# Splitting the expert weights on GpSimd under the attention stage, with all GpSimd constants built first

## What was changed

The low parts of the first four experts get a tile of their own, `WL`, whose first bytes also serve as the earlier `bigs`; those of the last four go to `KB`. GpSimd makes both parts: the eight rounded parts with the low parts of the first four right behind the FFN weight casts, and, after a wait for all score matmuls (`st_ps`, the readers of `KB`), the low parts of the last four. Only behind these comes the first `rstd_of`. ScalarE's eight copies in the waves are gone. All constants of GpSimd are built before its wait for `bo_ok`, in the same instructions as before.

```diff
-        bigs = sb("bigs", [HB, WD])
...
-        W13L = [(KB, QT)[e // NG][:, e % NG, :] for e in range(NE)]
+        NL = NE // 2
+        WL = sb("WL", [P, NL, 2 * EI], F32R)
+        W13L = [WL[:, e, :] if e < NL else KB[:, e - NL, :] for e in range(NE)]
+        bigs = WL[0:HB, :, :].bitcast(F32).rearrange("p e n -> p (e n)")[:, 0:WD]
...
-        assert pf + NB == NS and 4 + 2 * NE <= pf + 1
+        assert pf + NB == NS
...
             G.tensor_scalar(CN2[:, :], CP, -2.0, None, ALU.mult).then_inc(cn_ok, 1)
 
+            step.link(G.memset(WS[:, :, :], BIG))
+            step.link(G.memset(WS[0:1, 0, 0:1], 0.0))
...
+
+            for h in range(2):
+                step.link(G.iota(J4[32 * h:32 * (h + 1), :], pattern=[[4, W]], base=0, channel_multiplier=-4 * CB,
...
+            for g in range(2):
+                step.link(G.iota(JH[g * HP:(g + 1) * HP, :, :], pattern=[[4 * CB, NB], [2, 2]], base=1, channel_multiplier=4,
...
+            step.link(G.memset(hs[:, :], 0.0))
+            G.memset(BS[:, :, :], 0.0).then_inc(c_walk, 1)
+            G.iota(JE[:, :, :], pattern=[[0, QO], [1, NE]], base=0, channel_multiplier=0,
+                   allow_small_or_imprecise_dtypes=True).then_inc(c_route, 1)
+
             pool.wait_ge(bo_ok, 1)
             pool.wait_ge(xn_ok, Q)
             for h in range(2):
@@ -390,22 +427,15 @@
             G.tensor_copy(WU[:, :], wi[:, HID:2 * HID])
             G.tensor_copy(WDN[:, :, :].rearrange("p c d -> p (c d)"), wi[:, 2 * HID:3 * HID]).then_inc(wf_ok, 1)
 
-
-            step.link(G.memset(WS[:, :, :], BIG))
-            step.link(G.memset(WS[0:1, 0, 0:1], 0.0))
...
-
-            for h in range(2):
-                step.link(G.iota(J4[32 * h:32 * (h + 1), :], pattern=[[4, W]], base=0, channel_multiplier=-4 * CB,
...
-            step.link(G.memset(level[0:32, :], 1.0 / BIG))
-            step.link(G.memset(level[32:HB, :], -1.0 / BIG))
+            pool.wait_ge(ld_w13, 16)
+            pool.wait_ge(dpre, 16 * RW)
+            for e in range(NE):
+                step.link(G.tensor_copy(W13H[:, e, :], W13[:, e, :]))
+                if e < NL:
+                    G.tensor_tensor(W13L[e], W13[:, e, :], W13H[:, e, :].bitcast(F32), ALU.subtract).then_inc(w_lo, 1)
+            pool.wait_ge(st_ps, NC)
+            for e in range(NL, NE):
+                G.tensor_tensor(W13L[e], W13[:, e, :], W13H[:, e, :].bitcast(F32), ALU.subtract).then_inc(w_lo, 1)
...
             pool.wait_ge(x2_ok, 1)
             rstd_of(2, 0, half, pow2_ok)
-            for g in range(2):
-                step.link(G.iota(JH[g * HP:(g + 1) * HP, :, :], pattern=[[4 * CB, NB], [2, 2]], base=1, channel_multiplier=4,
...
-            G.memset(BS[:, :, :], 0.0).then_inc(c_walk, 1)
-            G.iota(JE[:, :, :], pattern=[[0, QO], [1, NE]], base=0, channel_multiplier=0,
-                   allow_small_or_imprecise_dtypes=True).then_inc(c_route, 1)
             pool.wait_ge(x2_ok, 2)
             rstd_of(2, half, Q, pow2_ok)
...
             own = XO[:, :, :].rearrange("p q d -> p (q d)")
             G.tensor_tensor(own, own, T1[:, 0:QO * D], ALU.add).then_inc(xo_ok, 1)
-            for e in range(NE):
-                pool.wait_ge(w_hi, e + 1)
-                G.tensor_tensor(W13L[e], W13[:, e, :], W13H[:, e, :].bitcast(F32), ALU.subtract).then_inc(w_lo, 1)
             pool.wait_ge(x3_ok, 1)
             rstd_of(3, 0, QO, pow3_ok)
...
                 if w >= pf:
                     turned_round(w)
-                elif w >= 4 and w % 2 == 0 and w < 4 + 2 * NE:
-
-                    act.wait_ge(ld_w13, 16)
-                    copy(W13H[:, w // 2 - 2, :], W13[:, w // 2 - 2, :]).then_inc(w_hi, 1)
```

More of the change, by code:

```diff
@@ L261, in build @@
              "at_ok", "at_ps", "ci_ok", "came_ps", "hit_ok", "b_ps", "bs_ok", "bT_ps", "pm_ok", "e_ps"))
-        (on2_ok, oxT_ps, oxT_sb, oxh_ok, oxl_ok, lg_ps, w_hi, w_lo, eg_ps, eu_ps, si_ok, ac_ok, y_ps, y_ok, st_out) = map(
-            sem, ("on2_ok", "oxT_ps", "oxT_sb", "oxh_ok", "oxl_ok", "lg_ps", "w_hi", "w_lo", "eg_ps", "eu_ps", "si_ok",
+        (on2_ok, oxT_ps, oxT_sb, oxh_ok, oxl_ok, lg_ps, w_lo, eg_ps, eu_ps, si_ok, ac_ok, y_ps, y_ok, st_out) = map(
+            sem, ("on2_ok", "oxT_ps", "oxT_sb", "oxh_ok", "oxl_ok", "lg_ps", "w_lo", "eg_ps", "eu_ps", "si_ok",
                   "ac_ok", "y_ps", "y_ok", "st_out"))
@@ L381, in _ @@
             G.tensor_scalar(CN2[:, :], CP, -2.0, None, ALU.mult).then_inc(cn_ok, 1)
-            pool.wait_ge(bo_ok, 1)
-            pool.wait_ge(xn_ok, Q)
-            for h in range(2):
[L386 to L391, removed]
             step.link(G.memset(WS[:, :, :], BIG))
@@ L408, in _ @@
             step.link(G.memset(level[32:HB, :], -1.0 / BIG))
[L410 to L419, removed]
             for g in range(2):
@@ L438, in _, with rstd_of @@
                    allow_small_or_imprecise_dtypes=True).then_inc(c_route, 1)
+            pool.wait_ge(bo_ok, 1)
+            pool.wait_ge(xn_ok, Q)
+            for h in range(2):
+                G.tensor_tensor(X[:, h * half:(h + 1) * half, :], X[:, h * half:(h + 1) * half, :],
+                                bc(BIASO[:, :].unsqueeze(1), [P, half, D]), ALU.add).then_inc(bo_add, 1)
+            pool.wait_ge(ld_ffn, 16)
+            G.tensor_copy(WG[:, :], wi[:, 0:HID])
+            G.tensor_copy(WU[:, :], wi[:, HID:2 * HID])
+            G.tensor_copy(WDN[:, :, :].rearrange("p c d -> p (c d)"), wi[:, 2 * HID:3 * HID]).then_inc(wf_ok, 1)
+            pool.wait_ge(ld_w13, 16)
[7 more added lines that the diff above has]
+                G.tensor_tensor(W13L[e], W13[:, e, :], W13H[:, e, :].bitcast(F32), ALU.subtract).then_inc(w_lo, 1)
+            def rstd_of(n, t0, t1, done):
+                step.link(G.tensor_scalar(std[:, n, t0:t1], mv[:, n, t0:t1, 1], LN_EPS, None, ALU.add))
+                G.tensor_tensor(rstd[:, n, t0:t1], std[:, n, t0:t1], less_half[:, 0:t1 - t0], ALU.pow).then_inc(done, 1)
+            for h in range(2):
+                pool.wait_ge(x1_ok, h + 1)
+                rstd_of(1, h * half, (h + 1) * half, pow_ok)
+            pool.wait_ge(x2_ok, 1)
+            rstd_of(2, 0, half, pow2_ok)
             pool.wait_ge(x2_ok, 2)
```

## What the kernel has to compute

```python
x = x + cross_attention(layernorm(x), ctx, ctx, mask, Wq..Wo, norms)   # 16 heads of 8
x = x + ffn(layernorm(x), w_gate, w_up, w_down)                        # int weights, hidden 384
x = x + align(ctx, layernorm(x))       # DTW: distances, cumulative cost, backtrack, expand
# last layer, 8 experts of 256:
logits = x @ gate_w.T
mult, sel = sparse_mixer_top2(logits, 0.01)
h1 = einsum('th,eih->eti', x, w1);  h3 = einsum('th,eih->eti', x, w3)
y  = einsum('eti,ehi->eth', silu(h1) * h3, w2)
x  = x + einsum('eth,te->th', y, dense_w)
```

## Where the time went without the edit

| what | value |
|---|---|
| measured time, median of 3 | 192.37 us (191.91 to 192.45) |
| span of the profiled execution, slowest core | 190.0 us |
| GpSimd busy | 75.7 us, 40% |
| VectorE busy | 119.2 us, 63% |
| TensorE matmul busy | 118.4 us, 62% |
| GpSimd cast of 128x384 (`WG`) | 0.50 us |
| GpSimd constants now moved: `WS` to `level`, `JH` to `JE` | 36.17 to 46.1 us, 61.93 to 64.95 us |

### Profiler output for the unedited kernel

One profiled execution on the slowest core, in us unless ns is written; L12 is line 12 of the kernel. 1 busy time (PEld: TensorE's weight loads), 2 busy tenths in 40 slices (PEclk: granted clock), 3 DMA queues, 4 the chain that ended last, 5 costly groups with the idle time before them and its releaser, 6 DMA issues.

```text
span 190.0 us, 2934 instructions; the slowest of 8 cores (186.1 to 190.0 us)
## 1 busy us (share of the span) xinstructions
PE 118.4 (62%) x938; PEld 92.3 (49%) x938; DVE 119.2 (63%) x460; ACT 72.4 (38%) x172; POOL 75.7 (40%) x167
## 2 busy tenths in 40 slices
PE   6489987887986788232233256545113336799993
PEld 2045774776975547222232245444011113399993
DVE  1424387522248447999999999984774444486553
ACT  3112353245361647676667766663000000122220
POOL 7820000996013514765566566659970000100000
PEclk9955599999999999755555555555555555769999
DMA  5989950000000000420000000000000000000000
GB/s 160 70 232 237 292 213 3 2 0 0 3 2 0 0 5 22 121 49 0 0 0 0 2 3 0 0 2 3 2 0 0 0 0 0 0 0 3 0 3 28
DMA packets 2556, 6.92 MB, mean 36 GB/s; under 512 B 511, under 2 KB 1772, under 8 KB 2284
## 3 DMA queue, kind: packets, MB, share of 16 engines
q1 hardware_dynamic: 2396, 6.47, 13.8%
q10 hardware_dynamic: 144, 0.26, 0.5%
HBM read 5.52 MB, written 1.21 MB: 35 GB/s over the span
## 4 chain that ended last, share of the span: by engine, by line
PE 38%; DVE 37%; issue 12%; ACT 5%; DMA 4%; SPq 1%; POOL 1%; POOLq 0%; DVEq 0%; ACTq 0%
PE PS L1045 35%; DVE PT L884 9%; DVE hit L942 8%; DVE MM L900 5%; DMA SM<-in_small_dram 4%; DVE WS L915 3%; DVE WS L905 2%; ACT QT L482 1%; DVE top L780 1%; PE PS L1145 1%; DVE bst L680 1%; DVE VX L729 1%; DVE XN L687 1%; ACT PT L611 1%; ACT KB L536 0%
## 5 line engine op out<-in xcount | busy, mean ns | idle before, releaser
L1045 PE MATMUL PS<-ident,PT 32*64 32x20 f32 x216 | 16.4, 268 | 23.0 <-DVE PT L884 23.0
L1045 PEld LDWEIGHTS PS<-ident,PT 32*64 32x64 f32 x216 | 14.5, 209 | 24.6 <-DVE WS L905 24.4
L1045 PE MATMUL PS<-idle 128*128 128x512 bf16 x59 | 23.2, 502 | 3.7 <-POOL idle L338 1.5
L942 DVE SCALAR_TENSOR_TENSOR hit<-JH,PS,FT 128x16 f32<-128x16 f32 x39 | 15.1, 387 | 11.9 <-PE PS L1045 11.9
L884 DVE TENSOR_TENSOR_SCAN PT<-SQ,PT,QN 64x64 f32<-64x64 f32 x52 | 21.9, 423 | 0.6 <-ACT SQ L634 0.5
L1045 PE MATMUL PS<-hs,blk 128*128 128x1 f16 x39 | 7.3, 187 | 19.2 <-DVE hit L942 19.2
L458 POOL TENSOR_TENSOR QN<-WS 64x128 f32<-64x128 f32 x27 | 10.6, 392 | 19.7 <-DVE WS L905 19.7
L905 DVE TENSOR_TENSOR_SCAN WS<-MM,WS,DP 64x64 f32<-64x64 f32 x44 | 16.7, 379 | 1.5
L412 POOL TENSOR_SCALAR std<-mv 128x2 f32<-128x2 f32 x5 | 1.2, 231 | 37.9 <-DVE mv L683 37.9
L482 ACT ACTIVATE XNT<-PS 128x256 f32<-128x256 f32 x5 | 1.9, 380 | 36.4 <-PE PS L1393 34.0
L629 ACT ACTIVATE QN<-QN,tiny 64x128 f32<-64x128 f32 x27 | 10.9, 403 | 11.5 <-POOL QN L458 11.5
(11 more groups left out here) (252 smaller groups left out, 313.8 us busy)
## 6 DMA issues: line engine op xcount, KB each, us to landing
MW<-in_moe_dram SPq DMA_DIRECT2D x1, 2048.0 KB, 14.0
MW<-in_moe_dram SPq DMA_DIRECT2D x1, 1028.0 KB, 15.2
cost_skewed<-bigs SPq DMA_DIRECT2D x2, 448.0 KB, 4.9
wi<-in_ffn_dram SPq DMA_DIRECT2D x1, 576.0 KB, 9.3
DP<-cost_skewed SPq DMA_DIRECT2D x1, 416.0 KB, 4.7
AW<-in_attn_dram ACTq DMA_DIRECT2D x1, 258.0 KB, 3.0
X<-in_x_dram SPq DMA_DIRECT2D x2, 128.0 KB, 3.5
CX<-in_ctx_dram SPq DMA_DIRECT2D x1, 243.5 KB, 3.6
```

Source lines behind the costliest of these rows:

```text
L942: V.scalar_tensor_tensor(hit[:, :, :], JH[:, :, :], came, bc(FT[:, i // RW:i // RW + NB, i % RW, i // RW].unsqueeze(2), [P, NB, 2]), ALU.i ...
L1045: return nc.tensor.matmul(o, l, r, start=start, stop=stop, **kw)
```

## On the chip

The edit cost 0.58% of the run time.

The changed kernel takes 193.28 us (median of 20 runs) against 192.31 us for the kernel before, measured beside it. The ratio is 1.0058, 95% interval 1.0032 to 1.0084: slower by 0.6%, about 1.1 us.

The account below looks back on a forecast made before the run. It took the path to be bound by VectorE and TensorE in program order, with GpSimd only holding them up: 192.4 - 5.5 + 5.0 + 0.3 = 192.2 us, plus 3.6 us for the low clock gives 195.8 us, range 192.0 to 198.3.

Parts of the forecast that it names:

- The gain in the walk: Path walk: eight `hit` steps wholly under GpSimd's subtractions each lose 0.69 us when these move away, 5.5 us gained.
- the prediction's way to a faster kernel: Clock holds through the gap, walk gains 5.7 us, slack absorbs some rstd delay: 191.5 us; faster by over 0.3%, chance 0.13.
- a half-covered first step: Path walk: the first step, partly under the subtractions, also speeds up, making the walk's full gain 5.7 us.
- Nothing from the ScalarE copies and the constants: Eight ScalarE copies and GpSimd's constants stood in slack; moving them gives nothing.
- The late rstd: FFN start: GpSimd's rstd waits behind four subtractions, from 51.87 to about 56.9 us; 5.0 us more, undiminished to the end.
- Contention under the attention: Copies and first four subtractions, some 10 us from 36.2 us on, end in time, with perhaps 0.3 us of contention.
- The clock: After TensorE's idle gap of about 5 us its clock halves through both FFN halves and costs, adding an estimated 3.6 us.
- The twelve down-projection matmuls: FFN on TensorE: 1.50 us at full clock, so 1.5 us more at half clock.

## Review

### Why the prediction was right in its direction and wrong in its size

The main cause of the outcome: GpSimd forms the FFN's first rstd in program order behind four weight subtractions that wait for the last score matmul. That opens a hole of 5.3 us on the path and brings TensorE's clock down behind it for 1.2 us more, together slightly more than the 5.5 us that the walk gains. With the four subtractions left out the kernel takes 186.4 us, 3% under the kernel before, where the changed one takes 193.3.

- **The gain in the walk, forecast 5.5 us: right.** The walk went from 26.0 to 20.5 us. With eight such subtractions put back beside it, it took 26.1 us and the kernel 199.5 us. The further 0.2 us that the prediction's way to a faster kernel took from a half-covered first step is not there: the first `hit` took 0.47 us in both kernels.
- **Nothing from the ScalarE copies and the constants: right.** The stretch of the waves is the same to 0.1 us with and without the copies. With the constants alone built first the time was 192.2 us, ratio 1.0003 (0.9977 to 1.0029).
- **The late rstd, forecast 5.0 us, with nothing to fill the hole: right**, 5.3 us measured. The subtractions began 0.15 us after the matmul that they wait for and took 4.93 us. With the rstd put ahead of them, the stretch from GpSimd's addition of the bias to the first rstd, 23.7 us in the changed kernel, was back at 18.4 us, and the kernel took 189.5 us.
- **Contention under the attention, forecast 0.3 us: it did not show.** Beside the copies and the first four subtractions VectorE mostly works from PSUM, or waits: its reductions of 128x616 elements from PSUM took 0.80 us in both kernels. Without the last four subtractions, but with all the others, it was 18.4 us from GpSimd's addition of the bias to the first rstd and 7.8 us from there to the second, as in the kernel before.
- **The clock, forecast to fall and to cost 3.6 us: the fall was right, the size was the step that failed.** The prediction took the clock as low through both FFN halves and the costs, and doubled the TensorE work there. It stayed low for the first half only. In the trace of the slowest core it was at 0.50 (1.2 GHz) from about 59 to 66 us and at 1.00 (2.4 GHz) through the rest of the FFN and the costs. The twelve down-projection matmuls, priced at 1.5 us more, took 1.50 us on every core, as before. What ran slow were the transposes, the last attention values and the twelve gate and up-projection matmuls (0.41 us each for 0.28). The stretch from the first rstd to the second took 9.7 us for 7.8, that is 2.0 us. With the hole filled with idle matmuls it took 7.7 us and the kernel 192.2 us, ratio 0.9995 against 1.0058, so that the clock is worth 1.2 us in the timed runs; the two intervals together leave 0.4 to 2.0 us. The Trainium skill, page "TensorE: Matmul & The Clock Gate", section "What's actually happening", has two states of the clock, idle and busy, and the granted clock of this case, 0.50 and 1.00, agrees.
- **Where the long slow stretch had been taken from.** In the load stage of the kernel before, the slowest core's clock was at 0.50 from 10 to about 23 us. The eight cores of that execution were not alike: over 10 to 24 us five averaged 0.51 to 0.57 and three 0.84 to 0.88, these back at 1.00 by 16 us. In the FFN all eight were back within 6 us of TensorE's first matmul after the hole. TensorE was busy nearly all the time in both stages until the clock rose, and no run shows why the one stretch is longer than the other.

Without the clock the sum of the measured terms is 192.3 - 5.5 + 5.3 = 192.1 us, and the kernel with the hole filled took 192.2. With the clock's 1.2 us it is 193.3 us, the measured time; as the 1.2 us is the difference of two such times, this second sum is no check of its own. The 2.0 us of the profiled execution lie at the edge of what the timed runs leave, and that execution was a longer one than the median; in a second profiled execution with the same FFN stage, that of the walk loaded again, the stretch took 9.2 to 9.9 us. Which of the two figures is nearer stays open.

### What to carry to other kernels

Before work is moved into an engine's idle time, look at what stands behind it in that engine's program: an off-path engine that makes one small value for the path (an rstd of 1 us) must have it ahead of any work that waits for something later. GpSimd subtractions of 1.23 us, beside a chain of short VectorE instructions with two inputs in SBUF, stretched each step of it from 0.53 to 1.22 us; put such work where VectorE reads PSUM or waits, and count again at the new place, as four subtractions put beside two normalisations gave back 1.8 us there. A hole in TensorE's work is to be priced twice, once for itself (5.3 us here) and once for the clock behind it (1.2 us). How long the clock stays low cannot be carried over from another stage: here it was 13 to 14 us on five of eight cores in the load stage, 3 to 7 us on the other three, and about 7 us in the FFN.

### What the runs showed of the hardware

- A GpSimd memset held VectorE up as well. With the constants first, a VectorE instruction of 128x8 elements took 4.53 us for 0.17, until the 4.57 us memset of `WS` ended. Who starts first matters: in the changed kernel it took 3.75 to 4.64 us on the four cores where it began after the memset, and 0.15 to 0.29 us on the four where it began before it. With only the constants built first the time did not change (ratio 1.0003); that the load stage goes by its transfers and by TensorE at half clock would explain it, but no run isolated that. By the rule of the Trainium skill, page "SBUF — State Buffer", section "Who interferes with whom", that `tensor_scalar` on SBUF can run in a mode with both ports and is then blocked for the whole GpSimd instruction if that was issued first; the trace agrees. By the same rule two SBUF inputs contend only with a GpSimd instruction that reads, and the two-input product for `KN` took its usual 0.29 us under two iotas, 15.54 to 18.79 us (timeline of the changed kernel):

```profile
16.70 0.29 DVE L719 TENSOR_TENSOR KN<-KN,qkw 77x128 f32<-77x128 f32 x1
```

- A short idle stretch may or may not bring the clock down. With the first rstd put ahead of the four subtractions, TensorE waited 2.6 us for the slowed normalisations on all cores. On six of eight the clock fell to 0.50 for about 3 us, and the stretch from the first rstd to the second took 10.7 to 11.0 us. On two it stayed at 1.00, and the stretch took 9.6 us, which is the 7.8 us of the kernel before and the 1.8 us of contention.
